# Attention's transfer queue: rows of maxima ahead of the stacks of their quad, and stacks in four groups of five transfers

**Profile.** The page is one execution under the profiler, slowest core; times in us unless marked ns, Lnnn a source line. Parts: engine busy times, 40 slices in busy tenths (PEclk is TensorE's granted clock), DMA queues, the critical chain, the costliest instruction groups (busy, mean ns, idle before and its releaser), DMA issues.

```text
span 1897.0 us, 25880 instructions
## 1 busy us (share of the span) xinstructions
PE 1445.0 (76%) x8536; PEld 830.8 (44%) x8537; DVE 1133.7 (60%) x1621; ACT 855.2 (45%) x1199; POOL 613.6 (32%) x726
## 2 busy tenths in 40 slices
PE   5616623999974999865578888787878888878797
PEld 2205412888874888851123333333323333333233
DVE  6684210666654555535467777676767676857783
ACT  2202100443322555531355656555646555655565
POOL 2107776000024666630122223232323233222251
PEclk9967655999985999985789998888879888988999
DMA  5504210655665555567636464555555555646420
GB/s 179 177 0 142 78 56 12 221 208 213 224 218 183 167 162 163 156 134 110 116 66 118 96 105 93 96 102 98 96 93 107 93 97 101 111 80 106 91 60 23
DMA packets 141457, 225.36 MB, mean 119 GB/s; under 512 B 21624, under 2 KB 102904, under 8 KB 134712
## 3 DMA queue, kind: packets, MB, share of 16 engines
q1 hardware_dynamic: 124216, 188.43, 42.5%
q0 software_dynamic: 17152, 35.74, 7.1%
HBM read 132.08 MB, written 90.32 MB: 117 GB/s over the span
## 4 chain that ended last, share of the span: by engine, by line
PE 24%; DMA 17%; DVE 5%; SPq 4%; ACT 3%; issue 1%; another core or an unknown queue 0%; DVEq 0%; ACTq 0%
DMA at_stack<-at_top_part 17%; PE at_ps_pv L1542 9%; PE at_ring L1530 6%; PE at_ring L1517 5%; DVE at_top L1440 4%; SPq L1279 3%; ACT at_pt L1393 2%; PE at_ps_w L1570 1%; DMA at_stack<-at_o_unit 1%; PE at_ps_w L1560 1%; PE at_ps_w L472 1%; PE at_ps_w L1553 0%; DVE at_on_part L1464 0%; DVE at_top_part L1445 0%
## 5 line engine op out<-in xcount | busy, mean ns | idle before, releaser
L1440 DVE TENSOR_REDUCE at_top<-at_ring 128x2 f32<-128x1024 f32 x512 | 619.9, 1221 | 293.5 <-PE at_ring L1517 279.4
L1393 ACT ACTIVATE at_pt<-at_ring 128x1024 f32<-128x1024 f32 x512 | 510.6, 1025 | 383.4 <-PE at_ring L1530 358.5
L1530 PE MATMUL at_ring<-at_stack 58*128 58x512 f32 x1024 | 263.4, 527 | 147.1 <-DMA at_stack<-at_top_part 133.3
L1542 PE MATMUL at_ps_pv<-at_pt,at_vx 128*32 128x512 f32 x2048 | 303.8, 668 | 5.3 <-ACT at_pt L1393 2.0
L1517 PE MATMUL at_ring<-at_stack 56*128 56x512 f32 x1024 | 246.1, 478 | 56.1 <-DMA at_stack<-at_o_unit 26.3
L1530 PEld LDWEIGHTS at_ring<-at_stack 58*128 58x128 f32 x1024 | 100.6, 199 | 384.8 <-DMA at_stack<-at_top_part 143.0
L1351 POOL COPY at_vx<-at_v_raw 128x256 f32<-128x256 f32 x64 | 25.1, 395 | 677.0 <-PE at_ps_pv L1542 653.9
L1517 PEld LDWEIGHTS at_ring<-at_stack 56*128 56x128 f32 x1024 | 108.5, 208 | 173.2 <-ACT at_pt L1393 119.4
L1002 POOL DMA_INDIRECT ex_xg<-scratch_xn,ex_stage x144 | 139.4, 968 | 81.3 <-POOL ex_stage L996 45.4
L598 POOL DMA_INDIRECT scratch_table<-sh_stage_token,sh_stage_place x128 | 127.6, 997 | 48.8 <-issue 42.3
L1360 POOL DMA_INDIRECT at_yg<-scratch_y,at_stage x128 | 122.5, 957 | 39.8 <-issue 31.1
(11 more groups left out here) (179 smaller groups left out, 2243.8 us busy)
## 6 DMA issues: line engine op xcount, KB each, us to landing
scratch_qk<-sh_qk_part SPq DMA_DIRECT2D x128, 256.0 KB
at_stack<-scratch_qk SPq DMA_DIRECT2D x128, 256.0 KB
scratch_y<-ex_y SPq DMA_DIRECT2D x72, 256.0 KB
at_stack<-scratch_qk SPq DMA_DIRECT2D x128, 128.0 KB
x_in<-in_x SPq DMA_DIRECT2D x16, 512.0 KB, 4.7
scratch_xn<-xn SPq DMA_DIRECT2D x16, 512.0 KB, 3.2
sh_part<-in_x SPq DMA_DIRECT2D x16, 512.0 KB
scratch_v<-sh_v_out SPq DMA_DIRECT2D x16, 512.0 KB
```

Of the source, the lines that this page charges most:

```text
L1393: nc.scalar.activation(pt[t][:, pi], ring[place["st", k] % RING][:], ACT.Exp, scale=float(HD) ** -0.5).then_inc(exp_ready, 1)
L1440: v.tensor_reduce(top[u % 2][:].rearrange("p (r c) -> p r c", r=2)[:, :, 4 * pi + t], ring[place["s", k] % RING][:], AX, ALU.max).then_inc ...
L1530: last = nc.tensor.matmul(ring[place["st", k] % RING][:, r, :], stack[1][b % 2][rows, 2 * q + pi, t * P:(t + 1) * P], stack[0][b % 2][rows ...
L1542: last = nc.tensor.matmul(ps_pv[32 * i:32 * i + 32, :], vx[:, t, 4 * (u % Q) + i, :], pt[t][:, i % 2, i // 2, :], start=(t == 0), stop=(t ...
```

**Timings so far.**

| | us |
|---|---|
| median of 3 runs | 1898.07 |
| lowest and highest | 1896.49, 1913.38 |
| profiled execution, its own time | 1898.76 |
| its span, first to last instruction | 1897.0 |

**Computes.**

```python
block_mask = (c >= thresh) | jnp.eye(M, dtype=bool)          # M = 8 blocks
scores = jnp.einsum('bhqd,bhkd->bhqk', q, k) * SCALE
scores = jnp.where(tmask, scores, -jnp.inf)
probs = jax.nn.softmax(scores, axis=-1)
out = jnp.einsum('bhqk,bhkd->bhqd', probs, v)
out = out.transpose(0, 2, 1, 3).reshape(B, N, D)
return out @ proj_w.T + proj_b
```

**Patch.**

`load_stack` is cut into `load_half(b, g, r)`, five transfers each; the start of the phase still calls both halves together. In the loop over units, `top_rows(u + 1)` comes first. Then, in quad 0, `load_part(b)`. The halves of group 1 of batch b + 1 go out in quads 0 and 1 of batch b, those of group 0 of batch b + 2 in quads 2 and 3, each behind a wait for the same count as before; `load_v(b + 2)` follows the half of quad 2, and the store of the result stands last in quad 3. No transfer has another size, and the counts that TensorE waits for are the same.

```diff
-            def load_stack(b, g):
+            def load_half(b, g, r):
                 i = b % 2
                 here = stack_here[i][g]
                 pairs = slice(4 * g, 4 * g + 4)
...
+            def load_stack(b, g):
                 for r in range(2):
...
+                    load_half(b, g, r)
...
             for u in range(U):
                 b, q = u // Q, u % Q
-                if q == 0:
-                    if 1 <= b and b + 1 < B:
-                        sp.wait_ge(st_in_psum, 8 * u)
-                        load_stack(b + 1, 1)
-                    load_part(b)
-                if q == 2 and b + 2 < B:
-                    sp.wait_ge(st_in_psum, 8 * u)
-                    load_stack(b + 2, 0)
-                    load_v(b + 2)
                 if u + 1 < U:
                     top_rows(u + 1)
+                if q == 0:
+                    load_part(b)
+                if q < 2 and 1 <= b < B - 1:
+                    sp.wait_ge(st_in_psum, 8 * Q * b)
+                    load_half(b + 1, 1, q)
+                if q >= 2 and b + 2 < B:
+                    sp.wait_ge(st_in_psum, 8 * (Q * b + 2))
+                    load_half(b + 2, 0, q - 2)
+                    if q == 2:
+                        load_v(b + 2)
                 if q == 3 and b >= 1:
                     store_out(b - 1)
```

More of the change, by code:

```diff
@@ L1261, in load_stack @@
                 pairs = slice(4 * g, 4 * g + 4)
-                for r in range(2):
[L1263 to L1271, removed]
+                q, k = (dram["qk"][s, b, g].rearrange("x (d r j) n -> r x d (j n)", r=2, j=4)[r] for s in range(2))
+                rows = lambda s, at, n: f32(stack[s][i][64 * r + at:64 * r + at + n, pairs, :]).rearrange("p j n -> p (j n)")
+                sp.dma_start(rows(0, 0, HD), q[0]).then_inc(here, 16)
+                sp.dma_start(rows(0, HD, 2 * HD), q).then_inc(here, 16)
+                sp.dma_start(rows(1, 0, 2 * HD), k).then_inc(here, 16)
+                sp.dma_start(rows(1, 2 * HD, HD), k[0]).then_inc(here, 16)
+                mask = dram["mask"][b].rearrange("(r m j) n -> r m j n", r=2, j=PAIRS)[r]
+                sp.dma_start(f32(stack[1][i][64 * r + MASK0:64 * r + TOP0, pairs, :]), mask[:, pairs, :]).then_inc(here, 16)
+            def load_stack(b, g):
+                for r in range(2):
+                    load_half(b, g, r)
             def top_rows(u):
```

**Predicted.** Bound: TensorE waiting for rows of maxima queued behind stack transfers, 28 waits sharing 113.0 us, plus slow clock behind them. Sum: 1898.8 - 176 (attention without these stalls) - 3 (`part` behind the rows) = 1720 us; range 1704 to 1780.

**Outcome.** The edit saved 8.6% of the run time.

The changed kernel takes 1741.2 us (median of four runs, 1723.8 to 1749.4) against 1901.8 for the one before (four runs); the ratio is 0.914, with a 95% interval of 0.905 to 0.922. The forecast was 1720, the range 1704 to 1780. The profiled execution is the slowest of the four, 1749.42 us, with a span of 1747.7.

The account below looks back on a forecast made before the run.

Parts of the forecast that it names:

- The slow clock behind each: TensorE at 1.2 GHz for some 4 us behind each of 28 waits for rows; 62 us in the cross-check.
- The steady batch: Batches 1 to 13 of the attention without stalls: 49.6 us each instead of 62.2, saving 164 us.
- the gap 1 to 2: Time between the splits of maxima of quads 1 and 2, forecast at 12.2 us from 11.98 and 13.33.
- `part` behind the rows of unit 1: In batch 0, 0.5 MB leaves the queue ahead of these rows; 3 us saved, bounds 0 and 4.
- The gap 2 to 3: Time between the splits of maxima of quads 2 and 3, with the projection in it, forecast at 13.7 us.
- Batch 0 as a whole: First batch of the attention: 5 us saved in its gap 2 to 3 and 3 by `part`.
- Cost 0: Halves in four quads drain before the next unit's rows are needed, bursts of 9.8 to 10.0 us; no time lost.
- A: Rows late again behind bursts with `part` and values, 4 us or more over the reckoning; 1775 us, chance 0.16.
- B: Rows of maxima slow of themselves, ten us whatever is ahead in the queue; 1896 us, chance 0.03.
- C: Every unit's rows wait behind the half of the unit before, four tails for two; 1958 us, chance 0.04.
- turn-taking of the Trainium skill: DMA engines alternate between queues, so rows can meet gathers in quads 1 and 2: 1.5 us against 3.0 to spare.
- T + 7.2: Time when TensorE needs the rows in quads 0 and 2, in us after T, the first row's issue.

Follow-up runs that it names:

- Split only: Changed kernel, but each half, `part` and values again go ahead of the rows of their quad; 1734.8 us, ratio 0.899 to the kernel before.
- order only: Changed kernel with rows still first, but stacks again in two groups of ten transfers a batch; 1751.4 us, ratio 0.910 to the kernel before.
- No gathers: Changed kernel without the gathers of the experts' rows from batch 2 on; 1662.6 us, one run, part of the output left out.
- The last group: The last two experiments, No gathers and the thin start, run beside the kernel before, which took 1879 us there.
- the change again: The changed kernel with no edit, run once more beside the start spread; 1744.4 us, ratio 0.917 to the kernel before.
- the load doubled: Changed kernel with 768 KB more behind each half, into a spare tile nothing reads; 1905.0 us, ratio 0.988 to the kernel before.
- the thin start: Changed kernel with one half of a stack per quad in batch 0 and its `part` only in quad 3; 1718.2 us, ratio 0.896 to the kernel before.
- the start spread: Changed kernel with only one half of batch 1's stacks ahead of unit 1's rows, the others later; 1737.4 us, ratio 0.911 to the kernel before.

**Why the prediction was right, and where its sizes were off.**

**The cause.** Right. Rows of maxima stood behind ten stack transfers, and with that gone 28 of 29 waits went. The slow clock behind each went too, as reckoned (0.92 to 1.00 over 62 us), so that the saving is larger than the 113 us of idle time in those 28 waits. Split only and order only show that the wait is set by when the load ahead of the rows has drained.

**What it is worth.** I had 176 us and 3 for `part`; the attention gave 159.1. The 20 us are:
- The steady batch, 49.6 forecast and 50.65 measured: 13 x 1.05 = 14 us, and 1.6 in batch 14. The mis-sized term is the gap 1 to 2, 12.2 forecast and 13.0 measured. I took it from the earlier trace rows, from a gap of 11.98 that followed a stall. No gathers shows that 12.0 is the pace without gathers' 0.9 us. That those 0.9 us are hidden behind a stall is likely, not shown. The gap 2 to 3 was 14.0 for 13.7. The last group had 13.6 for it with gathers and without, so this difference came between groups of runs, and no cause was found.
- `part` behind the rows of unit 1: 3 us forecast, nothing measured. The gap is 35.2 in both profiles (before and after). The spread of that one wait, 16.1 to 20.8 us over five starts alike, is as large as the term.
- Batch 0 as a whole gave 4 us of the 8 forecast, those 3 among the 4 missing. Its gap 1 to 2 was 15.1 where it had been 12.6, both behind the long wait (in the change again it was 12.7), and its gap 2 to 3 fell by 6.6 where I had 5. Batch 15 took 0.7 us more.

That the time as a whole lies 21 us from the forecast is in part luck. I took the phases ahead of the attention as unchanged; the attention began 9.7 us later than before in the first profile, and 5.9 us earlier in that of the change again.

**The halves.** Cost 0 was right, with more room than reckoned: `part` and a half drain in 6.8 us, not 9.8. I took the rate of the whole burst of ten transfers and `part` (16.0 us), and order only had it again, 15.8 us. But cut in two the same load takes 6.8 and, without `part`, some 5 us (1242.9 to 1248.0 in batch 6). One rate for all was also wrong: within a burst it ran from 89 GB/s (1243 to 1244) to 377 in order only (1246 to 1247, where `part`, issued last, is due), and reached 366 in the change (1233 to 1234, where `part` is issued first). The sizes in that sum were slips too: a half with `part` is 1344 of 2176 KB, not 1376 of 2240, which is 62% and changes nothing.

**Rivals.** A (late rows behind larger tails) was not seen in the change. Order only has it, 13 times 0.9 us, and a slow clock, which A's upper price has behind each wait, followed only two of them. B (rows slow of themselves) is out: nothing in the rows changed, and 28 of 29 waits went. C came only with the load doubled. The turn-taking of the Trainium skill (DMA: Bandwidth & Descriptors, on queues, rings and completion order), for which I had given A some weight, showed no late rows in the quads with gathers of the change. What gathers did cost came by ScalarE, and the section on queues says nothing of that.

**What I had left out.** I priced the order as the gain and the split as a risk. Either alone gives nearly all of the gain (141.5 us by the order, 146.1 by the split, 150.5 by both, over the 13 batches): two groups behind the rows fit into a unit and a half, or, in four groups, what stands ahead of them drains before they are needed. A sum for each edit alone would have shown that; by my own figure, with a half and `part` ahead of them the rows land at T + 7.0 and are needed at T + 7.2.

**What to carry to other kernels.**

Where a small, urgent transfer shares a queue with loads, reckon for each place when what is ahead has drained against when it is needed; order and size are two means to the same end, and either may do. Then look at the start, where the same mistake is made once with a larger load: here the profile of the thin start shows another 14 us, which the times as a whole are too spread to confirm. And take the pace of a stage without stalls from units that did not follow a stall; those behind one can run faster than the steady pace.

**What was unexpected of the hardware.**

- Ten stack transfers issued in one go, with `part`, take 15.8 to 16.0 us of full DMA engines; in two goes of five, 12 us apart, 6.8 and 5, or 12 together. In the attention the engines are equally busy (0.56) at 99 GB/s before and at 122 after; order only, with groups of ten, needs 0.67 for 122. With twice the load they were full at 149. Why the larger groups take longer was not tried.
- Beside the last of four gathers on GpSimd's queue one exponential of ScalarE started 0.9 us late in every batch, with its input ready; without gathers it did not (gap 12.9 against 12.0 us). In split only the same stood beside quad 2's gathers in seven of 13 batches, for 0.8 us.
- TensorE's clock stayed at 1.00 behind 11 of 13 waits for rows in order only, and fell behind two of 1.75 and 1.76 us. It fell at 900 us in the thin start too, where idle stretches of 1.02, 0.49, 2.13 and 0.82 us came one behind the other.
- TensorE, VectorE and ScalarE each stood for 1.9 to 3.1 us with no releaser on their core that the profile names, in the start spread near 938 and in the thin start near 900. In both GpSimd was issuing the last two of four gathers meanwhile (to 937.92 and 899.76), and the DMA engines were full. That this is the lateness beside gathers once more is likely by its place, not shown.
